# A transformer block with plain scores 22 slots ahead, and a reordered opening

**Profile.** One profiled execution on the slowest core, in us unless ns is written; L12 is line 12 of the kernel. 1 busy time (PEld: TensorE's weight loads), 2 busy tenths in 40 slices (PEclk: granted clock), 3 DMA queues, 4 the chain that ended last, 5 costly groups with the idle time before them and its releaser, 6 DMA issues.

```text
span 1066.0 us, 16927 instructions
## 1 busy us (share of the span) xinstructions
PE 1006.0 (94%) x5705; PEld 385.5 (36%) x5705; DVE 878.9 (82%) x1231; ACT 698.8 (66%) x1369; POOL 612.2 (57%) x907
## 2 busy tenths in 40 slices
PE   2689999999999999999999999999999999999996
PEld 1223333434333343434333343434334343433333
DVE  7897999998988889788897978888898878888630
ACT  0026677666667766676777667677766767677693
POOL 7142848467374846747484764748375574845452
PEclk8568999999999999999999999999999999999999
DMA  4520201011021111101120210212111011110000
GB/s 134 161 72 5 56 30 54 35 45 54 16 57 40 50 38 46 53 16 56 44 57 30 57 42 16 59 41 57 39 50 40 25 58 34 56 40 3 12 14 32
DMA packets 38697, 48.59 MB, mean 46 GB/s; under 512 B 18385, under 2 KB 25298, under 8 KB 38610
## 3 DMA queue, kind: packets, MB, share of 16 engines
q1 hardware_dynamic: 38466, 46.93, 15.0%
q10 hardware_dynamic: 144, 0.57, 0.2%
HBM read 33.59 MB, written 12.58 MB: 43 GB/s over the span
## 4 chain that ended last, share of the span: by engine, by line
PE 78%; DVE 16%; ACT 2%; issue 2%; DMA 2%; POOL 0%; POOLq 0%; DVEq 0%; SPq 0%
PE cps L560 21%; PE scT L548 18%; PE sc L535 18%; DVE negm L790 9%; PE misc L502 6%; PE misc L524 4%; PE misc L510 2%; PE misc L515 2%; PE misc L474 2%; DVE gt L820 1%; PE sc L548 1%; PE misc L476 1%; ACT probs L661 1%; PE misc L489 1%; DVE craw L848 1%
## 5 line engine op out<-in xcount | busy, mean ns | idle before, releaser
L790 DVE TENSOR_REDUCE negm<-sc 128x2 f32<-128x1024 f32 x512 | 606.4, 1211 | 120.0 <-PE sc L535 117.7
L661 ACT ACTIVATE probs<-scT 128x512 f32<-128x512 f32 x960 | 521.8, 595 | 234.8 <-PE scT L548 230.3
L535 PE MATMUL sc<-K,Q 72*128 72x512 bf16 x1024 | 359.8, 394 | 36.3 <-DVE negm L790 18.8
L548 PE MATMUL scT<-Q,K 75*128 75x512 bf16 x960 | 367.8, 385 | 2.5 <-ACT probs L661 2.5
L560 PE MATMUL cps<-probs,V 128*32 128x512 f32 x2048 | 275.7, 610 | 0.6 <-ACT probs L661 0.5
L548 PEld LDWEIGHTS scT<-Q,K 75*128 75x128 bf16 x960 | 94.7, 99 | 241.0 <-ACT probs L661 170.7
L1010 POOL TENSOR_TENSOR hh<-gt,up 128x352 f32<-128x352 f32 x64 | 59.6, 932 | 169.7 <-ACT up L645 108.3
L535 PEld LDWEIGHTS sc<-K,Q 72*128 72x128 bf16 x1024 | 99.4, 99 | 145.6 <-DVE negm L790 58.4
L999 POOL TENSOR_TENSOR hh<-hh,hmag 128x704 f32<-128x704 f32 x32 | 53.8, 1682 | 84.1 <-DVE hmag L745 84.1
L995 POOL TENSOR_TENSOR hh<-hh,hst 128x704 f32<-128x704 f32 x32 | 44.4, 1386 | 62.8 <-DVE hst L861 62.8
L560 PEld LDWEIGHTS cps<-probs,V 128*32 128x32 f32 x2048 | 40.4, 108 | 91.3 <-ACT probs L661 58.5
(11 more groups left out here) (122 smaller groups left out, 1039.2 us busy)
## 6 DMA issues: line engine op xcount, KB each, us to landing
Q<-q_scr SPq DMA_DIRECT2D x64, 288.0 KB
q_scr<-qp SPq DMA_DIRECT2D x64, 96.0 KB, 1.9
K<-k_scr SPq DMA_DIRECT2D x96, 48.0 KB
x_all<-x SPq DMA_DIRECT2D x16, 256.0 KB, 5.7
rep<-d_scr SPq DMA_DIRECT2D x16, 256.0 KB, 3.3
out<-ob SPq DMA_DIRECT2D x16, 256.0 KB, 2.0
k_scr<-kp SPq DMA_DIRECT2D x48, 32.0 KB
Q<-mrow SPq DMA_DIRECT2D x64, 12.0 KB
```

The lines of the kernel that those rows point to most:

```text
L535: nc.tensor.matmul(sc[:, q % NS, :], Q[0:KC, par, h, t * P:t * P + P], K[0:KC, par, h // GH, :], start=True, stop=True).then_inc(s_sc, 1)
L548: nc.tensor.matmul(transposed(b, e), K[0:KM, par, g, c * P:c * P + P], Q[0:KM, par, GH * g + j, :], start=True, stop=True).then_inc(s_scT, 1)
L661: nc.scalar.activation(probs[:, e % NP, :], transposed(b, e), ACT.Exp, scale=SCALE).then_inc(s_exp, 1)
L790: nc.vector.tensor_reduce(negm[:, g, col:col + 2], sc[:, q % NS:q % NS + 2, :], AX.X, ALU.max, negate=True).then_inc(s_max, 1)
```

**Starting point.**

- time, median of 3: 1064.64 us (1064.33 to 1066.76)
- the profiled execution: time, span: 1067.76 us, 1066.0 us
- busy: TensorE, VectorE, ScalarE, POOL: 94%, 82%, 66%, 57%
- first plain scores begin: 32.04 us, after a wait of 16.27 us for Q's load
- POOL's three roundings of the weights: 16.13 to 23.86 us
- transposed scores begin in the chain: 76.28 us
- TensorE clock, share of full: 32 to 76, 76 to 90, 90 to 152 us: 0.62, 0.51, 1.00
- iteration 15 begins in the chain: 1004.03 us
- last context matmul of batch 15 begins: 1050.13 us

**Task.**

```python
xn = _layernorm(x, axis=-1)
q = (xn @ Wq.T + bq).reshape(b, t, 16, 8)   # 16 heads of 8
k, v = ...                                  # 4 heads of 8, repeated 4 times
scores = jnp.einsum('bthd,bshd->btsh', rope(q), rope(k)) * scale
probs = jax.nn.softmax(scores, axis=2)      # over s
attn = jnp.einsum('btsh,bshd->bthd', probs, v).reshape(b, t, 128) @ Wo.T + bo
h = silu(fp4_linear(xn, w_gate)) * fp4_linear(xn, w_up)      # 352 wide
out = x + attn + fp4_linear(h, w_down)
```

**Change tried.** The plain scores and their maxima of all batches form one stream that is 22 slots ahead of the transposed scores, instead of exactly one iteration of 32. Iteration -1 thus computes 22 pairs of batch 0, from slot 10 on, and iteration 15 computes the last 10 of batch 15, in its first slots. Its transposed scores move to the `sc` banks from tile 24 on. The units of iteration -1 have a table of their own. POOL's order within an iteration follows. In the opening, POOL's rounding of the weights waits for the normalisation of batch 1, which comes after VectorE's split of the first q; the first loads of K are issued by ScalarE's queue instead of SyncE's; the load of the feed-forward weights is issued behind ScalarE's first activation; the statistics of batches 2 to 5 move to slot 8 of iteration -1; batch 1 is normalised ahead of them. The later statistics and root steps are spread over other slots.

```diff
+LAG = 22
+LAST_SCORES = SLOTS - LAG
+WEIGHTS = 16
+FIRST_UNITS = {13: ("xnT", 2, 0), 15: ("k", 2, 0), 17: ("q", 2, 0), 19: ("qrot", 2, 0),
+               21: ("mT", 1, 0), 23: ("v", 2, 0), 31: ("mT", 1, 1)}
...
+def ended(i, n):
+
+    return i == NB or (i == NB - 1 and n > LAST_SCORES)
...
-                    for what, k in ORDER if "B" in st else LAST_ORDER:
+                    for what, k in LAST_ORDER if ended(i, n) else ORDER:
...
-                        if what == "s" and "B" in st and 2 * n + k >= 0:
-                            scores(i + 1, 1 - par, 2 * n + k)
+                        tile = TILES * i + 2 * (n + LAG) + k
+                        if what == "s" and 0 <= tile < NB * TILES:
+                            scores(tile // TILES, tile // TILES % 2, tile % TILES)
...
-            act.dma_start(wf[:], w_ffn).then_inc(s_wf, 16)
             act.wait_ge(s_set, 1)
             nc.scalar.activation(warm[:, :], eps[:, :], ACT.Sqrt, bias=eps[:, 0:1])
+            act.dma_start(wf[:], w_ffn).then_inc(s_wf, 16)
...
             def prepare():
                 deviation(1)
+                act.wait_ge(s_kw, 3 * 16)
+                act.wait_ge(s_ones, 7)
+                for half in range(2):
+                    load_k(act, 0, 0, half)
+                deviation(2)
+                nc.scalar.activation(warm[:, :], eps[:, :], ACT.Exp)
...
             def prepare():
 
-                statistics(range(2 * TT, EARLY * TT))
                 invert_deviation(1)
+                normalise(1, 1)
...
+                    pair = SLOTS * i + n - 1 + LAG
+                    if n % 2 == 0 and 0 <= pair < NB * SLOTS:
+                        maximum(pair // SLOTS, pair % SLOTS)
...
+                    if i == -1 and n == 8:
+                        statistics(range(2 * TT, EARLY * TT))
...
             def body(i, par, st):
+                if "O" in st:
+                    mask_context(i - 1, 1)
                 if "C" in st:
                     split_max(i, 2)
...
             def round_weights():
 
+                pool.wait_ge(s_xn, 2)
                 pool.wait_ge(s_wq, 6)
```

More of the change, by code:

```diff
@@ L51 @@
 EARLY = 6
-GROUPS = (slice(0, TT), slice(TT, EARLY * TT), slice(EARLY * TT, NB * TT))
-STAT_SLOTS = (4, 9, 19, 21, 23, 26, 30)
+GROUPS = (slice(0, TT), slice(TT, 2 * TT), slice(2 * TT, EARLY * TT), slice(EARLY * TT, NB * TT))
+STAT_SLOTS = (4, 9, 20, 23, 25, 26, 30)
 ROOT_BATCH = 3
-ROOT_FIRST, ROOT_STEPS = 6, 16
+ROOT_SLOTS = (4, 8, 9, 10, 12, 14, 16, 18, 20, 21, 23, 25, 26, 27, 30, 31)
+ROOT_STEPS = len(ROOT_SLOTS)
 ROOT = (2.0 ** 63.5) * 0.9715
@@ L101, in units @@
     out = {}
-    for n, (kind, db, k) in UNITS.items():
+    for n, (kind, db, k) in (FIRST_UNITS if i == -1 else UNITS).items():
         on = STAGE[kind] in st
@@ L295, in last_batch, with in_sc @@
             return b == NB - 1
+        def in_sc(b, e):
+            return last_batch(b) and e >= 2 * (LAST_SCORES + 2)
         def transposed(b, e):
-            return sc[:, e % NS, :] if last_batch(b) else scT[:, e % 2, :]
+            return sc[:, e % NS, :] if in_sc(b, e) else scT[:, e % 2, :]
         def gate(eng, s, v):
@@ L326, in load_x, with load_k @@
                           x[b].rearrange("p (t c) -> p t c", t=TT)).then_inc(s_x[b], 16)
+        def load_k(eng, b, par, half):
+            for j in range(3):
+                eng.dma_start(K[24 * j:24 * j + 24, par, 2 * half:2 * half + 2, :],
+                             bass.AP(tensor=k_scr.tensor, offset=2 * half * S,
+                                     ap=[[KV * S, HD], [32 * S, 3], [1, 2 * S]])
+                             ).then_inc(s_k[half], 16)
         def gather_sums(sp, b, gp):
@@ L358, in load_max @@
                 sp.dma_start(Q[KC:KM, par, GH * g:GH * g + GH, :], mrow[:, :]).then_inc(s_m[g], 16)
[L360 to L366, removed]
             def store_q(b, g):
@@ L403, in body @@
                         store_k(i + 2, j)
[L404 to L407, removed]
                     for g in range(KV):
@@ L417, in body @@
                         sp.wait_ge(s_kw, 3 * 16 * (i + 3))
-                        load_k(i + 2, par, 0)
+                        load_k(sp, i + 2, par, 0)
                 if "C" in st:
@@ L432, in body @@
                     if "S" not in st:
-                        load_k(i + 2, par, 1)
+                        load_k(sp, i + 2, par, 1)
             def load_rest():
@@ L542, in scoresT @@
                     pe.wait_ge(s_m[g], 16 * (b + 1))
-                if last_batch(b) and e < NS:
+                if in_sc(b, e) and not in_sc(b, e - NS):
                     pe.wait_ge(s_max, 32 * NB)
                 else:
-                    ring = NS if last_batch(b) else 2
+                    ring = NS if in_sc(b, e) else 2
                     gate(pe, s_exp, TILES * b + e - ring + 1)
@@ L571, in body @@
                 for n in range(0, SLOTS, 2):
-                    if "W" in st and n == SLOTS // 2:
+                    if "W" in st and n == WEIGHTS:
                         transpose_weights()
-                    for what, k in ORDER if "B" in st else LAST_ORDER:
+                    for what, k in LAST_ORDER if ended(i, n) else ORDER:
                         if what == "T" and "C" in st:
                             scoresT(i, par, 2 * n + k)
-                        if what == "s" and "B" in st and 2 * n + k >= 0:
-                            scores(i + 1, 1 - par, 2 * n + k)
+                        tile = TILES * i + 2 * (n + LAG) + k
+                        if what == "s" and 0 <= tile < NB * TILES:
+                            scores(tile // TILES, tile // TILES % 2, tile % TILES)
                         if what == "c" and "O" in st and n == 0:
@@ L593, in body @@
                             prev = u if bank(u[0], u[1]) is misc else prev
-                if "B" in st:
-                    scores(i + 1, 1 - par, TILES - 1)
             iterate(pe, body)
@@ L666, in body @@
                 for n in range(SLOTS):
-                    if "W" in st and n == SLOTS // 2:
+                    if "W" in st and n == WEIGHTS:
                         copy_weights()
-                    if "C" in st and (n % 2 == 0 or "B" not in st):
+                    if "C" in st and (n % 2 == 0 or ended(i, n)):
                         exponential(i, 2 * n)
@@ L675, in body @@
                             squash(us[n])
-                    if "C" in st and "B" in st and n % 2:
+                    if "C" in st and n % 2 and not ended(i, n):
                         exponential(i, 2 * n)
@@ L699, in root_step @@
             def root_step(k):
-                late = GROUPS[2]
+                late = GROUPS[3]
                 v, r, s = var[:, :], root[:, :], std_all[:, late]
@@ L705, in root_step @@
                 else:
-                    dve.wait_ge(s_mv, 3)
+                    dve.wait_ge(s_mv, 4)
                 if k == 0:
@@ L895, in body @@
                 for n in range(SLOTS):
-                    if "B" in st and n and n % 2 == 0:
-                        maximum(i + 1, n - 1)
+                    pair = SLOTS * i + n - 1 + LAG
+                    if n % 2 == 0 and 0 <= pair < NB * SLOTS:
+                        maximum(pair // SLOTS, pair % SLOTS)
                     if "O" in st and n == 1:
@@ L903, in body @@
                         take(us[n])
-                    if "B" in st and n % 2:
-                        maximum(i + 1, n - 1)
+                    if n % 2 and 0 <= pair < NB * SLOTS:
+                        maximum(pair // SLOTS, pair % SLOTS)
                     if n % 2 and n - 1 in us and us[n - 1][0] == "gate":
@@ L917, in body @@
                         split_first_q()
-                    if 0 <= i < ROOT_BATCH and n in STAT_SLOTS:
+                    if i == -1 and n == 8:
+                        statistics(range(2 * TT, EARLY * TT))
+                    if i == -1 and n == 30:
+                        invert_deviation(2)
+                    if 0 <= i < 3 and n in STAT_SLOTS:
                         first = EARLY * TT + 2 * (len(STAT_SLOTS) * i + STAT_SLOTS.index(n))
                         statistics(range(first, min(first + 2, NB * TT)))
-                    if i == ROOT_BATCH and 0 <= n - ROOT_FIRST < ROOT_STEPS:
-                        root_step(n - ROOT_FIRST)
-                    if n == 2 and "A" in st:
+                    if i == ROOT_BATCH and n in ROOT_SLOTS:
+                        root_step(ROOT_SLOTS.index(n))
+                    if n == 2 and "A" in st and i != -1:
                         normalise(i + 2, par)
@@ L936, in body @@
                             hidden_magic(i, n // 20, par)
-                if "B" in st:
-                    maximum(i + 1, SLOTS - 1)
             iterate(dve, body, prepare)
@@ L1053, in body @@
             def body(i, par, st):
+                if "O" in st:
+                    mask_context(i - 1, 1)
                 if "C" in st:
                     split_max(i, 2)
```

(30 more changed lines are left out.)

**After the run.** The edit saved 0.51% of the run time.

The kernel after took 1060.01 us (median of 6 runs, 1058.82 to 1061.96); the kernel before took 1065.56 us beside it (1064.33 to 1067.19). The ratio is 0.9949, 95% interval 0.9932 to 0.9965: 0.5% faster, about half of what was forecast.

What follows compares the result with a forecast made beforehand. VectorE was taken to bound the opening, TensorE the stream from 90 us, and TensorE and ScalarE alternately the last batch; 1064.6 - 11.6 - 5.5 + 4.3 + 2.5 = 1054 us, range 1045 to 1062.

Steps and rivals of the forecast that it cites:

- The middle iterations I take as unchanged.: Steady iterations between the opening and the last batch: no change in their time was claimed, so no term in the sum.
- Strongest rival of the forecast: Third group's maxima finish about three slots before their slot 5 transpose; TensorE waits, 19 us return, 1073 us; slower: chance 0.08.
- The 10 pairs of maxima that leave the opening: Before batch 0's context work: 10 maxima of 1.16 us each enter the TensorE-bound stream, mostly hidden, saving 11.6 us.
- The 2.5 us that were to be given back to TensorE at half clock: Opening: batch 1's projections and the weight transposes, packed into fewer slots at half clock, cost about 2.5 us.
- The split of q behind POOL's rounding: Ahead of the first scores: with POOL's weight rounding ordered behind it, VectorE's split of q runs faster, returning 5.5 us.
- The last batch: End of the kernel: 20 score matmuls move in at 0.22 us each, costing 4.3 us if none fills a ScalarE wait.

**Why the prediction was right in direction and wrong in size.**

The forecast was 1054 us, 1.0% below the 1064.6 us of before; the measured change is 0.5%. The direction was right, the size was not, mainly because one sentence of the forecast failed.

**The step that failed: "The middle iterations I take as unchanged."** The forecast gave no reason for it. The steady ones became longer by 1.11 us each (61.50 to 62.61 us), and iterations 1 to 13 of the profiled execution together by 14.5 us, while the opening had gained 19.7 us. This is the main cause of the measured outcome. The change put POOL's rounding of the next batch's input ahead of the split of the next batch's first group of maxima, and its first operation then runs against VectorE's bound on the exponents of the first half of the hidden values (`hmag`), which takes 1.48 instead of 0.53 us in each of the steady iterations. VectorE's copy of the context sums is late behind it, and TensorE waits 0.41 us for the bank that it empties, and 1.14 instead of 0.53 us for later maxima. That swap alone, made in the kernel before, took an iteration from 61.50 to 62.50 us and the time to 1088.35 us, against 1066.95 us of the kernel before beside it. With the rounding moved to where POOL is idle, and the rest of the change in place, the iteration is 61.17 us and the kernel takes 1041.08 us, 0.9754 of the time before. The whole diff shows the swap (`split_max(i + 1, 0)` moves behind `rounding`), the excerpt printed with the change does not; the forecast had read the same effect in the opening, where POOL's rounding stretched VectorE's split, and did not ask where else the new order would bring it.

That the forecast missed the change by only 4 to 5 us is luck. The opening, iterations 0 and 14 and the last batch together came out 10.3 us better than forecast (5.1, 4.8 and 0.4 us), and this hid most of the 14.5 us that the middle lost.

The Trainium skill states the mechanism in "SBUF — State Buffer", section "Who interferes with whom": VectorE and GpSimd share one pair of SBUF ports; between a GpSimd operation and a VectorE operation in a 2-port mode, the one that issues first gets the pair for the whole instruction and the other blocks; and a VectorE operation with two inputs in SBUF contends with a GpSimd operation that reads SBUF. The traces agree: `hmag`, one float32 input in SBUF, stretched from 0.53 to 1.48 us and ended 0.39 us after POOL's operation; `gt`, VectorE's product for the gate, with two inputs, stretched from 0.52 to as much as 1.43 us; the maxima, which are reductions from PSUM, took 1.21 us on average in both kernels. That `hmag` runs in a 2-port mode is not shown by any run.

**Strongest rival of the forecast: TensorE waits for the transpose of the third group's maxima.** It was priced at 1.3 us in each of 15 iterations, and it did not happen. TensorE waited for POOL's parts of the maxima once in the whole run, 1.0 us. The time did come back in each middle iteration, as that sentence had it, but by another engine's wait.

**The opening: -14.6 us forecast, -19.7 us measured.**

- The 10 pairs of maxima that leave the opening, 11.6 us: from the first scores to iteration 0 it took 44.9 us before and 31.2 us after, 13.7 us less. The 2.5 us that were to be given back to TensorE at half clock did not come: TensorE's own pieces of the chain of waits add up to 12.5 us there before and 12.9 us after. The 2.1 us beyond the 11.6 were not taken apart; the normalisation of batch 1, 1.03 us of the chain before, is one part, as it moved into the time in which q travels.
- The split of q behind POOL's rounding, 5.5 us: its stretch, from the end of the multiplication ahead of it to its last part, went from 9.1 to 3.5 us, 5.5 us as forecast. The way of q through memory to the first scores became longer, 7.2 instead of 6.0 us, so some 4 us are left; with the wait of POOL taken away again, iteration 0 began 4.0 us later and the kernel took 1065.88 us.
- Not forecast: the first input landed 1.75 us earlier. With the weights' load put back, 1.3 us of it went.

The terms of the opening thus add to -13.7 - 5.5 + 1.2 - 1.7 = -19.7 us.

**The last batch: +4.3 us forecast, +3.9 us measured**, from the start of iteration 15 to the end. The closeness is partly luck: the profiled execution before ran at half clock for 3.4 us around the start of iteration 15 (granted clock 0.53 from 1004.85 to 1008.20 us). In two traces without that, the kernels before and after with POOL's rounding moved last, this stretch took 59.6 and 64.2 us, 4.6 us more. That fits 20 moved score matmuls of 0.22 us each that filled hardly any wait, but was not read from the waits.

**Iterations 0 and 14** were shorter by 1.0 and 3.8 us; the forecast had nothing of it. In iteration 0 TensorE's clock rose earlier: in the kernel before it ran at 0.50 for 12.8 us after the start of iteration 0, after the change for 7 us. In iteration 14 some 1.5 us are a short stretch of half clock in the profiled execution before. Another 2.1 us are a wait that the change takes away. In the kernel before, the transposed scores of batch 15 go to the `sc` banks from the first tile on, and TensorE waits for the last maxima:

```profile
1004.03 1.35 PE L548 MATMUL sc<-Q,K 75*128 75x512 bf16 x4 [2.11 <-DVE negm L790]
```

After, they move there from tile 24 on, and the list of TensorE's waits has no such wait in iteration 15.

**What to carry to other kernels.**

When a change reorders one engine's work, list for each new neighbour what the engine that shares a port with it is doing at that moment; a swap that is free on its own engine can stretch the other one's operation. In a kernel with a steady state, compare the start of one landmark from iteration to iteration before anything else: 1.1 us an iteration was plain there, and the shares of busy time hid it (TensorE 94% in both). Put long operations of the off-path engine where the critical engine does work that does not share the port, and check that the move did not only shift the meeting to the next operation.

**What the runs showed of the hardware that was not expected.**

TensorE's granted clock fell to 0.50, the lower of its two levels, for 3.4 us at single places of the steady middle, in some iterations and not in others of the same work. In the kernel after this happened once ahead of the end, in iteration 4, with TensorE dense during the fall but not ahead of it (window, its length, busy us of PE, PEld, DVE, ACT, POOL, then the clock, DMA share, GB/s):

```profile
344.00:347.00 3.00, 1.86 (x14) 0.54 (x7) 3.00 (x4) 1.09 (x2) 1.31 (x3) 1.00 0.65 206
347.70:350.90 3.20, 3.20 (x15) 0.75 (x14) 1.08 (x1) 1.53 (x5) 3.03 (x4) 0.50 0.07 17
```

That iteration took 64.14 us against 62.61 us, so one such stretch costs 1.5 us; in the kernel before with the two steps of POOL swapped, an iteration with one took 64.05 against 62.50 us. In the 3 us ahead of the fall TensorE had been busy for 1.86 us at the full clock; it had waited 1.14 us for a maximum and gone on at 346.57 us. In the kernels before, after and before with swapped steps, all seven such stretches ahead of the end begin 0.6 to 1.5 us behind the end of a TensorE wait of 1.1 to 2.1 us. The wait does not decide it alone: 13 iterations of the kernel after have the same 1.14 us, and only one of them has the fall. Why that one stays open. The kernel after with the rounding moved last, whose steady iterations have 0.2 us of this wait, had none between 65 us and its last 12 us, and its four runs lay within 0.4 us.
